# Expert network in pairs of lots, with a ring of nine weight places and products of constants ahead of it

## The edit

The ring gets nine places: two more are made from the units' tiles and from constants, and several tiles are laid over one another for it. Loads are put at other points of SyncE's order, and lot 8 waits for the second gather. The network goes by pairs of lots: both lots of a pair accumulate into one PSUM half, with zeros in the other lot's columns of the moving side, so a pair has one copy, and one set of turns, where there were two. The order within an iteration is turned round on PE, ACT and DVE. Constants come in two transfers. PE runs products of constants before it turns the second half's pooled rows. GpSimd's zeroing comes before its second `picked_ln`.

```diff
-RING = 7
+RING = 9
+        with nc.sbuf_tensor("constants_early", [P, EARLY], F32) as C, nc.sbuf_tensor("iota_int", [P, 2, CAND], mybir.dt.int32) as iota_i:
+            pass
+        early_weights = sb("early_weights", [P, LOT // 2])
...
+        late = sb("late_weights", [P, LOT])
...
-        z0, z2, z3 = tok(0), tok(1), tok(2)
-        y1, sl, gate_r, rk, tn = chan(3), chan(4), chan(5), chan(6), chan(7)
+        z0, z2, z3 = tok(0), tok(1), tok(6)
+        y1, sl, gate_r, rk, tn = chan(2), chan(3), chan(4), chan(5), chan(7)
...
+        ring = [halves(own[:, n, :]) for n in range(RING_OWN)]
+        ring += [(xt[:, 2:4, :, :].rearrange("p a g c -> p (a g c)"), work[:, 2 * UNIT:4 * UNIT]),
+                 halves(hid[:, :, :].rearrange("p a n -> p (a n)")), halves(late[:, :]),
+                 (early_weights[:, :], key_weights[:, :]),
+                 (work[:, 0:2 * UNIT], x1[:, :, :, :].rearrange("p a g c -> p (a g c)")), halves(work[:, 4 * UNIT:8 * UNIT])]
...
-            sp.dma_start(C[:, :], cst[:, :]).then_inc(cst_loaded, 16)
+            sp.dma_start(C[:, :], cst[:, 0:EARLY]).then_inc(cst_loaded, 16)
+            sp.dma_start(C_late[:, :], cst[:, EARLY:COLS]).then_inc(cst_loaded, 16)
...
+            def load_x_place():
+                sp.wait_ge(res_ready, UNITS)
+                sp.wait_ge(att_done, UNITS * 2)
+                load_lot(RING_OWN)
             def load_hidden():
                 sp.wait_ge(value_done, UNITS * CHUNKS)
-                load_lot(RING_OWN)
-            run_steps(sp, step, {0: load_first, UNITS - 1: load_hidden})
+                load_lot(RING_OWN + 1)
+            run_steps(sp, step, {0: load_first, UNITS - 2: load_x_place, UNITS - 1: load_hidden})
+            sp.wait_ge(recep_done, UNITS * 2)
+            load_lot(RING_OWN + 2)
+            load_lot(RING_OWN + 3)
+            sp.wait_ge(z2_turned, UNITS)
+            load_weight(RING_OWN + 4, 0)
             for par in range(2):
                 sp.wait_ge(x1_stored[par], 16 * (UNITS // 2))
             sp.wait_ge(z_ready[3], UNITS)
-            sp.wait_ge(res_ready, UNITS)
-            load_lot(RING_OWN + 1)
+            load_weight(RING_OWN + 4, 1)
+            for k in range(TOPK):
+                sp.wait_ge(gathered[k], 16 * 2)
+            sp.wait_ge(rk_turned, UNITS)
             sp.wait_ge(z3_turned, 1)
-            load_lot(RING_OWN + 2)
             sp.wait_ge(gate_done, UNITS)
-            load_lot(RING_OWN + 3)
+            load_lot(RING_OWN + 5)
...
 # GpSimd
             gather(1)
+            pool.wait_ge(exp_ready, UNITS)
+            nc.gpsimd.memset(ex[:, :], 0.0).then_inc(hact_zeroed, 1)
+            nc.gpsimd.memset(spare[:, 0:EXPERTS * 2 * BATCH], 0.0).then_inc(hact_zeroed, 1)
             picked_ln(1)
-            pool.wait_ge(exp_ready, UNITS)
-            nc.gpsimd.memset(hact, 0.0).then_inc(hact_zeroed, 1)
...
 # VectorE
+            for j in range(PAIRS + 3):
+                if j >= 3:
+                    sum_down(j - 3)
+                if 1 <= j <= PAIRS:
+                    pre(j - 1)
+                if j < PAIRS:
+                    for g in (2 * j, 2 * j + 1):
+                        add_share(g // TOPK, g % TOPK)
...
 # TensorE
             def keep_warm(n):
                 for _ in range(n):
-                    mm(kv[:, HALF:UNIT], ident[:, :], col("w_value"), start=True, stop=True)
+                    for h in range(2):
+                        mm(kv[:, HALF + h * EXPERTS * FC:HALF + (h + 1) * EXPERTS * FC], ident[:, :], col("ffn_b1"), start=True, stop=True)
...
             for q in range(2):
+                if q == 1:
+                    keep_warm(6)
                 pe.wait_ge(pooling, q + 1)
                 last = turn(ms[:, q * P:(q + 1) * P], pooled[:, q, 0, :], ident[:, :])
...
+            def up(j):
+                if j >= 2:
+                    pe.wait_ge(up_copied, j - 1)
+                for l in range(2):
+                    g = 2 * j + l
+                    pe.wait_ge(lot_loaded[g % RING][0], 16 * (g // RING + 1))
+                    for e in range(FG):
+                        last = mm(kv[32 * e:32 * e + 2 * BATCH, HALF * (j % 2):HALF * (j % 2 + 1)],
+                                  pooled_t[:, j, l, e, :], ring[g % RING][0][:, e * FFN:(e + 1) * FFN],
+                                  start=(l == 0), stop=(l == 1))
+                    last.then_inc(up_done, 1)
...
+            def down(j):
+                if j >= 2:
+                    pe.wait_ge(down_copied, j - 1)
+                for l in range(2):
+                    g = 2 * j + l
+                    pe.wait_ge(lot_loaded[g % RING][1], 16 * (g // RING + 1))
+                    pe.wait_ge(gelu_ready, g + 1)
+                    for e in range(FG):
+                        last = mm(ms[32 * e:32 * e + 32, HALF * (j % 2):HALF * (j % 2 + 1)], hact[:, j % 2, l, e, :],
+                                  ring[g % RING][1][:, e * FC * P:(e + 1) * FC * P], start=(l == 0), stop=(l == 1))
+                    last.then_inc(down_done, 1)
...
-            for g in range(LOTS + 3):
-                if g < LOTS:
-                    up(g)
-                if 1 <= g <= LOTS:
-                    turn_up(g - 1)
-                if 2 <= g < LOTS + 2:
-                    down(g - 2)
-                if g >= 3:
-                    turn_down(g - 3)
+            for j in range(PAIRS + 3):
+                if 2 <= j < PAIRS + 2:
+                    down(j - 2)
+                if j >= 3:
+                    turn_down(j - 3)
+                if 1 <= j <= PAIRS:
+                    turn_up(j - 1)
+                if j < PAIRS:
+                    up(j)
```

More of the change, by code:

```diff
@@ L27 @@
 LOTS = EXPERTS // FG
+PAIRS = LOTS // 2
 LOT = FG * (FFN + FC * P)
@@ L43 @@
 COLS = _at
+EARLY = COL["g1"][0]
 LN = {0: (1.0 + 1e-5, 1e-11), 1: (1.0, 4e-5), 2: (1.0, 4e-5), 3: (1.0, 1e-5)}
@@ L71, in sem @@
             return ctx.enter_context(nc.semaphore(name))
-        C = sb("constants", [P, COLS])
+        with nc.sbuf_tensor("constants_early", [P, EARLY], F32) as C, nc.sbuf_tensor("iota_int", [P, 2, CAND], mybir.dt.int32) as iota_i:
+            pass
+        early_weights = sb("early_weights", [P, LOT // 2])
+        sb("early_rest", [P, EARLY + 2 * CAND - LOT // 2])
+        C_late = sb("constants", [P, COLS - EARLY])
         ident = sb("ident", [P, P])
         gb0 = sb("g0_b0_twice", [P, 2, P])
-        w_kr = sb("w_key_recep", [P, HID + P])
-        w_hi = sb("w_key_recep_hi", [P, HID + P], F32R)
-        w_lo = sb("w_key_recep_lo", [P, HID + P], F32R)
+        with (nc.sbuf_tensor("w_key_recep", [P, HID + P], F32) as w_kr, nc.sbuf_tensor("w_key_recep_hi", [P, HID + P], F32R) as w_hi,
+              nc.sbuf_tensor("w_key_recep_lo", [P, HID + P], F32R) as w_lo, nc.sbuf_tensor("centre", [P, P], F32) as centre):
+            pass
+        key_weights = sb("key_weights", [P, LOT // 2])
         w_gate = sb("w_gate_centred", [P, EXPERTS])
-        centre = sb("centre", [P, P])
         bias_kr = sb("bias_key_recep", [P, CHUNKS + 1])
@@ L89, in col @@
         def col(name):
-            return C[:, COL[name][0]:COL[name][1]]
+            a, b = COL[name]
+            return C[:, a:b] if b <= EARLY else C_late[:, a - EARLY:b - EARLY]
         xt = sb("x_tok", [P, 4, GROUPS, P])
@@ L97, in metaformer_kernel @@
         res = sb("residual_tok", [P, 2, GROUPS, P])
-        y2_hi = sb("y2_chan_hi", [P, 2, UNIT], F32R)
-        y2_lo = sb("y2_chan_lo", [P, 2, UNIT], F32R)
+        with nc.sbuf_tensor("y2_chan_hi", [P, 2, UNIT], F32R) as y2_hi, nc.sbuf_tensor("y2_chan_lo", [P, 2, UNIT], F32R) as y2_lo:
+            pass
+        late = sb("late_weights", [P, LOT])
         hid = sb("hidden", [P, CHUNKS, UNIT])
@@ L131, in metaformer_kernel @@
         own = sb("expert_weights", [P, RING_OWN, LOT])
[L133 to L139, removed]
         iota_f = sb("iota_pos_tile", [P, 2, CAND])
@@ L161, in metaformer_kernel @@
         pooled = sb("pooled", [P, 2, 2, P])
[L162 to L165, removed]
+        hact = ex[:, :].rearrange("p (a l e r) -> p a l e r", a=2, l=2, e=FG)
+        spare = t1[:, 1, :, :].rearrange("p g c -> p (g c)")
+        pooled_t = spare[:, 0:EXPERTS * 2 * BATCH].rearrange("p (j l e r) -> p j l e r", j=PAIRS, l=2, e=FG)
+        hpre = spare[:, HALF:HALF + 4 * FC * FG * BATCH].rearrange("p (a l f e b) -> p a l f e b", a=2, l=2, f=FC, e=FG)
+        summed = lg[:, 0:4 * FG * BATCH].rearrange("p (a l e b) -> p a l e b", a=2, l=2, e=FG)
         ffn_t = sb("expert_out_chan", [P, BATCH, EXPERTS])
@@ L177, in metaformer_kernel, with halves @@
         final = res[:, :, :, :].rearrange("p a g c -> p (a g) c")
+        def halves(t):
+            return t[:, 0:LOT // 2], t[:, LOT // 2:LOT]
+        ring = [halves(own[:, n, :]) for n in range(RING_OWN)]
[3 more added lines that the diff above has]
+                 (work[:, 0:2 * UNIT], x1[:, :, :, :].rearrange("p a g c -> p (a g c)")), halves(work[:, 4 * UNIT:8 * UNIT])]
```

(124 more changed lines are left out.)

## The program it belongs to

```python
# t: [4, 16384, 128], xn = layernorm(t)
logits = xn @ gate_w.T + gate_b
probs = softmax(logits, axis=1)                    # over the tokens
vals, idx = top_k(probs.transpose(0, 2, 1), 8)     # per expert
pooled = einsum('bked,bke->bed', gathered_xn, topv)        # [4, 64, 128]
h = gelu(einsum('ebd,edh->ebh', [pooled, 1], weight1))     # weight1: [64, 129, 512]
out = einsum('ebh,eho->ebo', [h, 1], weight2)              # weight2: [64, 513, 128]
t = t.at[chosen].add(out * topv)
```

## The kernel as it stood

| | before |
|---|---|
| median of 3 runs | 1415.57 us (1413.63 to 1415.78) |
| time of the profiled execution | 1414.06 us |
| its span | 1412.3 us |
| PE busy | 1333.9 us (94%) |
| DVE busy | 1258.1 us (89%) |
| ACT busy | 1146.3 us (81%) |
| POOL busy | 1178.2 us (83%) |
| hardware DMA queue | 167.81 MB, 34.6% of 16 engines |
| weight transfers | 32, of 1024 KB each |

### Its profile

How to read it: one execution, slowest core, us unless ns; L and a number is a source line. 1 busy time by engine, 2 the same in 40 slices (tenths; PEclk the granted TensorE clock), 3 DMA queues, 4 the chain that set the end, 5 groups by cost and what they waited for, 6 DMA issues and landing times.

```text
span 1412.3 us, 22696 instructions
## 1 busy us (share of the span) xinstructions
PE 1333.9 (94%) x6248; PEld 873.2 (62%) x6248; DVE 1258.1 (89%) x2732; ACT 1146.3 (81%) x1664; POOL 1178.2 (83%) x1013
## 2 busy tenths in 40 slices
PE   6999999999999999999999999999999999995592
PEld 3666666666666666666666666666666666662231
DVE  6799999999999999999999999999999999886762
ACT  3888998889988889888899888998888988874240
POOL 5889999999999999999999999999999999834204
PEclk9999999999999999999999999999999999997697
DMA  2253333323332233323333332333223332326690
GB/s 89 96 205 103 120 118 101 102 96 119 119 113 95 91 117 119 119 89 101 108 120 120 98 101 98 119 119 109 99 91 117 119 118 91 104 76 210 258 408 33
DMA packets 69610, 170.40 MB, mean 121 GB/s; under 512 B 8128, under 2 KB 40384, under 8 KB 65344
## 3 DMA queue, kind: packets, MB, share of 16 engines
q1 hardware_dynamic: 68544, 167.81, 34.6%
q0 software_dynamic: 1024, 2.10, 0.5%
HBM read 102.24 MB, written 67.63 MB: 120 GB/s over the span
## 4 chain that ended last, share of the span: by engine, by line
PE 89%; POOL 3%; DVE 3%; DMA 2%; issue 2%; ACT 1%; SPq 0%; POOLq 0%; DVEq 0%; ACTq 0%
PE kv L966 31%; PE key L951 24%; PE misc L941 12%; PE misc L1042 8%; PE misc L951 6%; PE misc L1021 5%; DMA expert_weights<-wff_dram 2%; PE kv L1085 1%; POOL x_tok L445 1%; POOL out_dram L466 1%; PE misc L1109 1%; POOL rstd L363 1%; DVE t_tok L795 0%; DMA constants<-cst_dram 0%; PE key L1099 0%
## 5 line engine op out<-in xcount | busy, mean ns | idle before, releaser
L966 PE MATMUL kv<-hidden,constants 128*128 128x512 f32 x1024 | 498.1, 599 | 2.1 <-ACT hidden L483 2.1
L363 POOL TENSOR_TENSOR rstd<-var,minus_half 128x8 f32<-128x8 f32 x256 | 422.9, 1652 | 15.0
L478 ACT ACTIVATE hidden<-key,bias_key_recep 128x1024 f32<-128x1024 f32 x256 | 282.8, 1105 | 49.8 <-PE key L951 49.8
L966 PEld LDWEIGHTS kv<-hidden,constants 128*128 128x128 f32 x1024 | 180.9, 189 | 166.2 <-issue 113.4
L483 ACT ACTIVATE hidden<-hidden 128x1024 f32<-128x1024 f32 x256 | 271.3, 1060 | 8.1
L359 POOL TENSOR_TENSOR var<-stats,eps_of_sums 128x8 f32<-128x8 f32 x256 | 172.0, 672 | 105.9 <-DVE stats L647 94.0
L951 PE MATMUL key<-y_chan_hi,w_key_recep_hi 128*128 128x512 f32 x512 | 218.2, 426 | 0.0
L487 ACT ACTIVATE z_tok<-t_tok,shift,rstd 128x128 f32<-128x128 f32 x508 | 207.5, 479 | 7.4 <-POOL shift L366 7.4
L384 POOL TENSOR_TENSOR work<-work,g_b_twice 128x1024 f32<-128x1024 f32 x63 | 205.9, 3268 | 3.9 <-DVE work L750 3.1
L951 PE MATMUL key<-y_chan_lo,w_key_recep_hi 128*128 128x512 f32 x512 | 201.9, 394 | 0.0
L951 PE MATMUL key<-y_chan_hi,w_key_recep_lo 128*128 128x512 f32 x512 | 201.2, 393 | 0.0
(11 more groups left out here) (165 smaller groups left out, 2062.8 us busy)
## 6 DMA issues: line engine op xcount, KB each, us to landing
x_tok<-x_dram SPq DMA_DIRECT2D x64, 512.0 KB, 3.9
out_dram<-x_tok SPq DMA_DIRECT2D x64, 512.0 KB, 3.4
z_parked_rows<-z_blocks SPq DMA_DIRECT2D x252, 128.0 KB, 3.5
work<-z_parked_rows SPq DMA_DIRECT2D x63, 512.0 KB, 3.3
expert_weights<-wff_dram SPq DMA_DIRECT2D x16, 1024.0 KB, 12.1
work<-wff_dram SPq DMA_DIRECT2D x8, 1024.0 KB, 16.8
hidden<-wff_dram SPq DMA_DIRECT2D x4, 1024.0 KB, 11.5
x_tok<-wff_dram SPq DMA_DIRECT2D x4, 1024.0 KB, 11.1
```

What stands on the lines that cost most here:

```text
L363: tt(out=rs, in0=var, in1=g_half[:, 0:width], op=ALU.pow).then_inc(s, 1)
L478: nc.scalar.activation(hid[:, ch, :], kps[ch % 2][:, :], ACT.Relu, bias=bias_kr[:, ch:ch + 1]).then_inc(relu_done, 1)
L966: last = mm(kv[:, h * HALF:(h + 1) * HALF], col("w_value")[:, ch * P:(ch + 1) * P], hid[:, ch, h * HALF:(h + 1) * HALF], start=(ch == 0), ...
```

## Expected

The prediction took the weights' transfers to bound the expert network's end, with PE ending within a few us of them. Its terms, -9.9 - 1.6 - 1.0 + 2.0 = -10.5 us, gave 1405.0 us, range 1400.5 to 1409.0.

## Timing with the edit

Run time went down by 0.75%.

| | before | after |
|---|---|---|
| median | 1415.30 us (4 runs, 1413.63 to 1415.78) | 1404.69 us (4 runs, 1401.13 to 1406.86) |
| time of the profiled execution | 1414.06 us | 1406.86 us |
| its span | 1412.3 us | 1405.1 us |
| PE busy | 1333.9 us | 1327.5 us |
| DVE busy | 1258.1 us | 1259.2 us |

The ratio is 0.9925, 95% interval 0.9908 to 0.9942: faster by 10.6 us by the medians, and the 1404.69 us lie 0.3 us from the forecast 1405.0. The profiled execution is the slowest of its four, and its span is only 7.2 us under that of before; where the other 3 us went is shown further down.

A forecast was written before the change was run, and what follows sets the result against it.

The forecast's parts named there:

- Two lots fewer behind the start, -9.9 us: Expert network: seven lots instead of nine load after its start, 2 x 4.95 = 9.9 us less transfer.
- The end is set by the weights' transfers, not by TensorE: Expert network's end: PE waited 22.50 us on one chain of transfers; a lot costs PE 3.15 us, its transfer 4.95.
- A pair costs PE 5.12 us: Expert network on PE: four streams of products kept, turns halved, 5.12 us a pair, 41 us for eight.
- The constant products, -1.6 us: Network's start: first two lots at full clock, 3.60 us becomes about 2.0, first place freed sooner, -1.6 us.
- The second gather without loads beside it, -1.0 us: Second gather, ahead of the network: only lot eight now waits for it, before it had loads beside it; -1.0 us.
- Waits and a fuller drain, +2.0 us: Expert network: waits between DVE and PE's two turns, and the fuller pipeline drain, cost +2.0 us.
- DVE's load: Expert network on DVE: 2.48 us a lot, 4.96 a pair, hardly under PE's 5.12.

## Review

### Why the time came out as forecast, and which steps did not

**The main cause.** The change takes 10.0 us out of the expert network (56.47 to 46.45 us from its first product to the turn of its result), and it takes both halves of it, the two more weight places and the pairs, to do that. The network stood under two bounds some 5 us apart: the transfers of the weights that could not be loaded ahead, and TensorE's products and turns. With only one of the two parts, pairs with seven places left the network at 56.11 us, with PE waiting 10.6 us for weights, and nine places with single lots left it at 51.17 us, with PE waiting for none. Together they give 46.45 and, in a second profile, 46.25 us. The parts alone bring 0.4 and 5.3 us, the two together 10.0. The two kernels with one part alone also had the products of constants that PE runs ahead of the network. No run has those with seven places and single lots, and 1.65 of the 5.3 us are the first 16 records, which ran at the full clock for them.

**Two lots fewer behind the start, -9.9 us: right.** Seven against nine places, with pairs in both kernels, was 56.11 against 46.45 us, 9.7 us.

**"The end is set by the weights' transfers, not by TensorE": half right, and read from the wrong line.** The prediction took a chain piece of 22.50 us for the time that PE waited. It was the time of a transfer in a full queue, while PE was busy 18.90 of 22 us; by the list of waits PE waited for weights 3.4 us in all. With nine places and single lots no transfer held PE, and PE's 16 x 3.15 us gave 51.17 us. So TensorE was the next bound, about 5 us under the network of before, and the transfers alone could not give 10. The sum survived because it asked what PE needs for pairs and found it short enough.

**A pair costs PE 5.12 us: too high.** It is 4.6 us (1335.56 to 1340.19 us, turn to turn). Sixteen records in a row take 1.83 and 1.72 us where twice eight took 1.96 and 1.98; only the turns had been halved in the sum. It cost the forecast nothing: with the transfers of the late weights halved, DVE held the network at 5.04 us a pair, so PE's 4.6 us was not the next bound.

**The constant products, -1.6 us: the term that failed.** They did what was said of them, 3.60 us became 1.95 for the first 16 records. But the end hangs on the last transfers, and the first half of lot 15, the last lot, lands only 0.3 to 0.5 us earlier for it. PE arrives earlier, waits longer (3.85 instead of 2.55 us), its granted clock is 0.58 in the 4 us behind, and from that landing to the network's end it takes 10.7 instead of 9.0 us. Without the constant products the network took 45.08 us, 1.2 to 1.4 us less than with them. The time of that whole kernel, 1409.21 us and a ratio of 0.9945 with an interval that overlaps the changed kernel's, neither confirms nor refutes so small a gain. The step that failed is to book a saving at the head of a stage whose end another resource sets. With nine places and single lots, where PE set the end, the 5.3 us gained are made up of 3.4 us of waits and of these 1.65 us.

That the longer wait is what cost the clock is argued, not shown: it fell in both profiles with waits of 3.85 and 3.79 us and not behind 2.55 us, but with pairs and seven places it fell behind a wait of 2.07 us and stayed full behind one of 3.55 us, and no run filled the wait alone. The Trainium skill, page "TensorE: Matmul & The Clock Gate", section "Loop structure matters more than you think", says that a long wait for a DMA between matmuls lets the array go cold, so that the matmul behind it runs slowly. The waits of 3.85, 3.79 and 3.73 us agree with it; that of 3.55 us, with eight records in 1.04 us behind it, shows that such a wait doesn't always do so.

**The second gather without loads beside it, -1.0 us: too large.** From the first gather to the network it took 44.78 us before, 44.11 and 44.54 us in two profiles after, 0.2 to 0.7 us less. The gathers themselves did become faster, 3.7 us from issue to landing where it was 4.9 (medians of all 16 gathers), but the chain of that stretch goes mostly by the steps of choosing and pooling on DVE and GpSimd.

**Waits and a fuller drain, +2.0 us: right in size, mostly by luck.** From the arrival of lot 15's first half to the network's end it was 8.3 us before and 10.7 us after, +2.4. About 1.7 us of that is the slow clock of the paragraph above, and not DVE's order; 0.7 us is left for the drain of pairs. DVE's load itself was read rightly: 4.96 us a pair was forecast, and with the late transfers halved it held the chain at 5.04 us.

**How the sum still met: by luck in part.** The arrival of lot 15's first half moved by more than the two lots: from 48.2 to 35.8 us after the network's start, -12.4 against the -9.9 booked. Pairs with seven places, which have the same lots to load as before, already moved it by 3.7 us: the first load behind the start is issued 1.2 instead of 2.0 us after it, and in the 10 us that begin 6 us behind the start the queue carried 419 GB/s where it had carried 365. How much of the 3.7 us is the pairs' and how much the constant products', no run tells. The two places brought the other 8.7. With +2.4 for the drain, -10.0 is left. With -0.2 to -0.7 ahead of it the stages explain 10.2 to 10.7 us, and the medians differ by 10.6 and, in a second comparison, by 10.4 us. The misses in the gather and in the constant products were hidden by a gain that was not in the sum.

**The 3 us missing in the profile.** In the profiled execution the first finished unit was stored at 75.27 us, before at 72.06 us, and the lag stays to the end. PE is level with the kernel before up to 43.8 us. Then the granted clock, 1.00 from 44 us on before, stays at 0.50 until 47 us: 16 records take 3.59 us instead of 2.05, and at 55.07 us PE begins what it began at 51.91. In a second profile of the same code the clock was 1.00 from 44 us on, so this delay belongs to the execution. That profile stored its first unit at 74.21 us for another reason: its constants arrived 0.6 us later, an operation of DVE took 2.99 instead of 1.23 us, and PE was 2.2 us late at 40.38 us, ahead of the clock's rise. Over six profiles of kernels that share this start the first store came at 72.22 to 77.07 us, one of them with seven places at 72.95. Whether the change, which brings the constants in two transfers, has a small part in it is open, as the kernel before has one profile. The Trainium skill, page "TensorE: Matmul & The Clock Gate", section "What's actually happening", calls the number of slow matmuls at a kernel's start run-variable; the two profiles of the same code agree, with 3.59 and 2.05 us for the same 16 records.

### What to carry to other kernels

Where two resources are nearly equal bounds of a stage, test or price each part of a change with the other held: a part alone may bring almost nothing, and both together the full amount. Read how long an engine waited from the list of waits, not from the length of a transfer in the chain, which can pass through a queue that the engine never stood still for. A faster head of a stage whose end the transfers set mostly moves the wait: here 1.65 us at the head brought the last transfers 0.3 to 0.5 us forward. The granted clock behind a wait has to be read as well: it was 0.58 there, and cost 1.7 us.

### What the runs showed of the hardware

- Eight records of the expert products took 0.98 us between changes of the operation, sixteen in a row 1.83 us, and sixteen of the second kind right behind them 1.72 us; four turns took 0.59 us, eight in a row 1.03. By these differences about 0.12 us goes with a change between products and turns, and not with the products.
- PE's clock behind a wait for weights: with waits of 3.85 and 3.79 us the following 8 and 16 records took together 4.46 and 4.26 us, with a wait of 2.55 us 2.76 us. The length of the wait alone doesn't tell it: in the kernel with pairs and seven places the same numbers of records took 5.31 us behind a wait of 3.73 us, 2.76 us (1361.46 to 1364.22) behind one of 3.55 us, and 4.08 us (1351.51 to 1355.59) behind one of 2.07 us.
- The first finished unit is stored at 72.06 to 77.07 us over seven profiles, a spread of 5 us, and the stretch from there to the first gather agrees within 1 us. Part of the spread is the clock, which rose to stay between 42 and 50 us, in one profile after it had risen at 43 us and fallen again; part is there before it rises, with the arrival of the constants. Comparing stages of profiles shows differences of 1 to 2 us that medians with intervals of 0.2% can't, but each such difference rests on one profile, for the changed kernel on two.
